# Attention queries and keys projected channels first, their bf16 parts sent to the stacks by 1152 small SBUF-to-SBUF DMAs

## The chip, the cores and the metric

The kernel runs on one core of one Trainium2 chip. The metric is the device time of one execution in microseconds (us), lower is better. A whole small language-model tower is one program: embedding and a recurrent mixer, then the block with the attention that is changed here, then a state-space block, then a mixture of experts. Only the second of these stages is touched.

## The reference, cut to what matters

The stage is an attention block with an MLP in parallel, over 8 sequences of 512 tokens with 192 channels, 12 heads of 16 channels:

```python
h = layernorm(x) * gamma1 + beta1
f = h @ w1.T + b1                      # 768 MLP channels, then q, k, v of 192 each
...
q, k, v = heads_of(f[768:])            # 12 heads of 16
a = softmax(q @ k.T / 4) @ v
y = concat(gelu(mlp), a) @ w2.T + b2
```

(The lines stand for the reference's second stage; in the kernel each sequence's rows are also weighted by the bands that the reference's router gives.) What matters is that every head needs a 512 by 512 product of queries and keys with a contraction of only 16 channels.

## The kernel before, in words

The kernel keeps float32 accuracy in the product of queries and keys with bf16 matmuls. A float32 value is split into three bf16 parts (high, middle, low; `split_qk`), and a head's product is one matmul over a stack of `STACK` = 96 rows: six pairs of parts (`PAIRS`) times 16 channels. For queries the six slots of the stack hold the parts 0,0,0,1,1,2, for keys 0,1,2,0,1,0. `qT` and `c_kT` hold the stacks of all 12 heads with channels on partitions and the 512 tokens along the free axis; row 96 of `qT` holds minus the row maximum (row 96 of `c_kT` is ones), so that the second product comes out with the maximum already subtracted.

The work goes by turns, one turn for each sequence t (B = 8). A turn has 48 steps n (`NS`). Step n does one `scores` matmul (L1134, keys by queries, read by ScalarE's exponential L1308) and, 20 steps ahead (`LEAD`), one `maxima` matmul (L1118, read by VectorE's row maximum L948). So from n = 28 on, the maxima are those of the next sequence: group 0 (heads 0 to 3) of sequence t+1 from n = 28, group 1 from n = 44, group 2 from n = 12 of the next turn. Between these matmuls TensorE is given the rest by hand-written tables of steps: the transposes of the normed input, the projections `qk` (L1081), the values (L1099), the product with the values `weigh` (L1145, after every fourth step), and the output projection of the sequence before (`out_part`, L1177 to L1182). `between(t)`, ahead of a turn, has the six MLP tiles (L1107) and the end of the sequence before. These parts share three PSUM banks in the order that `work_order` lists.

How the stacks are made before the change, for sequence t+1 within turn t:

- TensorE projects tokens first: `qk(t, j)` gives 128 tokens by 384 channels (queries and keys), four times a sequence, at n = 3, 6, 9, 12.
- VectorE splits each into three parts (`split_qk`, L925 to L931).
- GpSimd copies the parts into the slots of a stack of tokens (`stack`, L886 to L891, six copies for each j).
- TensorE transposes these (`stack_transpose`, L1091), four heads at a time: 24 groups of four a sequence, 8 of them at n = 16 to 23, 8 at n = 32 to 39, 8 in `between`.
- ScalarE copies the transposed queries (`q_copy`, L1283), VectorE the keys (`k_copy`, L936), from PSUM to `qT` and `c_kT`.

SyncE (SP, a queue that does nothing but issue DMAs, one after the other) has in the loop over turns only one DMA for each group: L845 puts the negated row maxima into row 96 of `qT`. `scores` waits for it at n = 0, 16 and 32.

Of the kernel before, what the change touches and what calls it, by code (L numbers as in the profile page):

```python
# [8 lines left out]
BF16 = mybir.dt.bfloat16  # L9
# [719 lines left out]
STACK = PAIRS * HD  # L729
LIVE_E = 8  # L730
# [6 lines left out]
def work_order(by_end=False):  # L737
# [5 lines left out]
    order = [("y", 0, c) for c in range(2)] + [("qk", 0, j) for j in range(J)]  # L743
    order += [("st", 0, g, j, w) for g in range(2) for j in range(J) for w in range(2)]
    order += [("v", 0, j) for j in range(J)] + [("mx", 0, 0)]
    for t in range(B + 1):
# [5 lines left out]
        if here:  # L752
            order += [("mlp", t, 3)] + [("st", t, 2, 0, w) for w in range(2)] + [("mlp", t, 4)]
        if prev:
            order += [("xa", t - 1, c) for c in range(2)]
        if here:
            order += [("st", t, 2, 1, w) for w in range(2)] + [("mlp", t, 5)]
            order += [("st", t, 2, j, w) for j in (2, 3) for w in range(2)]
        if not here:
            order += [("out", t - 1, k) for k in range(2)]  # L760
            continue
        if ahead:
            order += [("y", t + 1, c) for c in range(2)]
        qk = [("qk", t + 1, j) for j in range(J)] if ahead else []
        out = [("out", t - 1, k) for k in range(2)] if prev else []
        if by_end:
            order += qk[0:2] + out[0:1] + qk[2:4] + [("mx", t, 1)] + out[1:2]
        else:
            order += out[0:1] + qk[0:3] + out[1:2] + qk[3:4] + [("mx", t, 1)]
        if ahead:  # L770
            order += [("st", t + 1, 0, n // 2, n % 2) for n in range(6)]
        order.append(("at", t, 0))
        if ahead:
            order += [("st", t + 1, 0, n // 2, n % 2) for n in range(6, 8)] + [("v", t + 1, j) for j in range(J)]
        order.append(("mx", t, 2))
        if ahead:
            order += [("st", t + 1, 1, n // 2, n % 2) for n in range(7)]
        order.append(("at", t, 1))
        if ahead:
            order += [("st", t + 1, 1, 3, 1), ("mx", t + 1, 0)]  # L780
# [3 lines left out]
def read_by_act(key):  # L784
    return key[0] in ("y", "mlp", "xa") or key[0] == "st" and key[4] == 0


def moe_attention_ffn(kit, a, x1, bands, moe, ssm):

    nc = kit.nc  # L790
    with kit.phase() as ctx:
# [4 lines left out]
        parts = sb("parts", [P, 2, 3, 2 * C], BF16)  # L796
        rest = sb("rest", [P, 2 * C])
        stacked = sb("stacked", [P, J, 2, HEADS, STACK], BF16)
# [17 lines left out]
        (next_in, var_ready, rstd_ready, yn_ready, y_ready, qk_split, stack_ready, w_psum, w_by_act,  # L816
         w_by_dve, m_psum, m_read, mx_ready, mxT_ready, s_psum, e_ready, av_done, a_read, out_psum, o_read, h_done) = kit.sems(
            "c_next_in c_var_ready c_rstd_ready c_yn_ready c_y_ready c_qk_split c_stack_ready c_w_psum "
            "c_w_by_act c_w_by_dve c_m_psum c_m_read c_mx_ready c_mxT_ready c_s_psum c_e_ready c_av_done c_a_read "
            "c_out_psum c_o_read c_h_done")  # L820
        max_placed = [kit.sem(f"c_max_placed{g}") for g in range(G3)]
        order = work_order()
# [26 lines left out]
        def _(pool):  # L849
# [25 lines left out]
            def stack(t):  # L875

                for j in range(J):
                    pool.wait_ge(qk_split, t * J + j + 1)
                    if t > 0:
                        pool.wait_ge(w_psum, filled["st", t - 1, 2, j, 1])  # L880
                    kit.apart(pool)
                    hml = parts[:, j % 2].rearrange("p s (w h d) -> p w h s d", w=2, h=HEADS)
                    q_part, k_part = hml[:, 0], hml[:, 1]
                    qs = stacked[:, j, 0].rearrange("p h (s d) -> p h s d", s=PAIRS)
                    ks = stacked[:, j, 1].rearrange("p h (s d) -> p h s d", s=PAIRS)
                    pool.tensor_copy(qs[:, :, 0:3, :], q_part[:, :, 0:1, :].broadcast_to([P, HEADS, 3, HD]))  # L886
                    pool.tensor_copy(qs[:, :, 3:5, :], q_part[:, :, 1:2, :].broadcast_to([P, HEADS, 2, HD]))
                    pool.tensor_copy(qs[:, :, 5, :], q_part[:, :, 2, :])
                    pool.tensor_copy(ks[:, :, 0:3, :], k_part)
                    pool.tensor_copy(ks[:, :, 3:5, :], k_part[:, :, 0:2, :])  # L890
                    pool.tensor_copy(ks[:, :, 5, :], k_part[:, :, 0, :]).then_inc(stack_ready, 1)  # L891

            finish_y(0)
            stack(0)
            finish_y(1)
            for t in range(B):
                if t + 1 < B:
                    stack(t + 1)
                if t > 0:
                    finish_h(t - 1)  # L900
                if t + 2 < B:
                    finish_y(t + 2)
# [3 lines left out]
        def _(dve):  # L906
# [11 lines left out]
            def split_qk(t, j):  # L918

                key = ("qk", t, j)  # L920
                qk, hml = bank(key)[:, 0:2 * C], parts[:, j % 2]
# [10 lines left out]

            def k_copy(t, g, j):
                key = ("st", t, g, j, 1)
                dve.wait_ge(w_psum, filled[key])
                dve.tensor_copy(kT[0:STACK, 4 * g:4 * g + 4, j * P:(j + 1) * P],  # L936
                                bank(key)[0:STACK, :].bitcast(BF16)[:, 0:4 * P].rearrange("p (h n) -> p h n", h=4))\
                   .then_inc(w_by_dve, 1)
# [49 lines left out]
            def between(t):  # L988
                if t > 0:
                    over_sum(t - 1, 2)  # L990
                for j in range(J):
                    k_copy(t, 2, j)

            def turn(t):
                prev, ahead = t > 0, t + 1 < B
                for n in range(NS):
# [17 lines left out]
                    if ahead and 16 <= n < 24 and n % 2:  # L1014
                        k_copy(t + 1, 0, (n - 16) // 2)
                    if n == 22:
                        over_sum(t, 0)
                    if ahead and 24 <= n < 28:
# [3 lines left out]
                    if t + 2 < B and n == 28:  # L1022
                        norm_stats(t + 2)
                    if ahead and n in (33, 35, 37):
                        k_copy(t + 1, 1, (n - 32) // 2)
                    if n == 39:
                        over_sum(t, 1)
                    if ahead and n == 39:
                        k_copy(t + 1, 1, 3)
                    if t + 2 < B and n == 40:  # L1030
                        norm_apply(t + 2)
# [7 lines left out]
            for j in range(J):  # L1039
                split_qk(0, j)  # L1040
            norm_apply(1)
            for g in range(2):
                for j in range(J):
                    k_copy(0, g, j)
# [15 lines left out]
        def _(pe):  # L1060
# [14 lines left out]
            def qk(t, j):  # L1075
# [1936 lines left out]
```

## Time and profile before

| | |
|---|---|
| median of 3 runs | 2303.66 us (2293.92 to 2312.55) |
| the profiled execution's own time | 2317.06 us |
| its span in the trace | 2314.6 us |
| the changed stage in the span | from about 317 to 1041 us |
| TensorE matmul busy | 2050.8 us, 89% |
| TensorE weight load busy | 1312.5 us, 57% |
| VectorE busy | 1190.1 us, 51% |
| ScalarE busy | 798.5 us, 35% |
| GpSimd busy | 519.0 us, 22% |

Time that a DMA-issuing queue spends on issuing is not counted as busy, so SP has no line. A share of busy time is a mean over four stages with different limits; what the change is worth has to be read in its own stage. A matmul's busy time includes its way through the array, so that matmuls which start 0.22 us apart show 0.38 us each; costs on TensorE are therefore taken from start to start.

### The profile page before, as it was taken

Reading aid. Unit: us, or ns where it says so; the run is one execution under the profiler, and the core shown is the slowest. Engines: PE = TensorE matmul, PEld = TensorE weight load, DVE = VectorE, ACT = ScalarE, POOL = GpSimd, SP = SyncE. Lnnn points to the kernel's source line nnn. Section 1 sums busy time; section 2 is a strip of 40 time slices with the busy share of each in tenths; the row PEclk is TensorE's granted clock in tenths of the full one; section 3 lists DMA queues with packets and bytes.
Section 4 is the critical chain, followed back from the end, with each engine's and each line's share of the span. In section 5 each row is a group of like instructions: output and inputs, shape, how many; then the busy total and the mean of one; then the engine's idle time right before and its main releaser. Section 6 shows DMA issues by size and latency. Waiting matters only on the chain. (4 is left out here: it accounts for less than half of the span.)

```text
span 2314.6 us, 29806 instructions
## 1 busy us (share of the span) xinstructions
PE 2050.8 (89%) x10848; PEld 1312.5 (57%) x10848; DVE 1190.1 (51%) x2815; ACT 798.5 (35%) x1347; POOL 519.0 (22%) x718
## 2 busy tenths in 40 slices
PE   5996528899999999986999999879999999999997
PEld 2343413355455455443666666646556888888886
DVE  5887565665575575525667666534721222222221
ACT  2433003544544544545455445412111211111111
POOL 5200131132233134002111111110064223222222
PEclk9987558999999999997999999978999999999999
DMA  2600000000000000000000000020023122222311
GB/s 62 231 17 0 1 12 1 1 1 1 1 1 1 1 1 1 1 1 26 6 5 6 6 6 5 6 93 1 1 80 106 38 67 58 61 56 58 71 33 20
DMA packets 42131, 66.10 MB, mean 29 GB/s; under 512 B 10362, under 2 KB 34206, under 8 KB 39713
## 3 DMA queue, kind: packets, MB, share of 16 engines
q1 hardware_dynamic: 25858, 48.43, 6.3%
q0 software_dynamic: 16128, 15.76, 3.9%
q8 instruction: 87, 1.43, 0.3%
q14 instruction: 58, 0.48, 0.1%
HBM read 35.66 MB, written 30.03 MB: 28 GB/s over the span
## 5 line engine op out<-in xcount | busy, mean ns | idle before, releaser
L1308 ACT ACTIVATE e<-c_ps_s 128x512 f32<-128x512 f32 x384 | 220.6, 598 | 257.6 <-PE c_ps_s L1134 256.9
L948 DVE TENSOR_REDUCE row_max<-c_ps_m 128x1 f32<-128x512 f32 x384 | 255.2, 686 | 65.2 <-PE c_ps_m L1118 59.2
L2605 DVE TENSOR_TENSOR e_f<-e_ps_u,e_gate 128x512 f32<-128x512 f32 x120 | 83.0, 692 | 271.2 <-ACT e_gate L2887 179.1
L2406 POOL DMA_INDIRECT out<-m_o,m_row_of x80 | 125.7, 1572 | 281.9 <-issue 261.5
L1118 PE MATMUL c_ps_m<-c_kT,qT 96*128 96x512 bf16 x384 | 154.4, 403 | 27.6 <-DVE row_max L948 26.7
L1134 PE MATMUL c_ps_s<-qT,c_kT 97*128 97x512 bf16 x384 | 152.0, 399 | 23.8 <-DMA qT<-max_rows 14.0
L2822 PE MATMUL e_ps_o<-m_w,e_f 128*128 128x192 f32 x960 | 162.6, 326 | 0.9 <-DVE e_f L2605 0.9
L2822 PEld LDWEIGHTS e_ps_o<-m_w,e_f 128*128 128x128 f32 x960 | 158.1, 190 | 3.3 <-DVE e_f L2605 1.3
L2887 ACT ACTIVATE e_gate<-e_ps_g 128x512 f32<-128x512 f32 x120 | 71.7, 597 | 242.3 <-PE e_ps_g L2796 162.3
L2790 PE MATMUL e_ps_g<-m_xT,m_w 128*128 128x256 f32 x480 | 129.6, 392 | 1.0 <-DVE h L2437 1.0
L2790 PE MATMUL e_ps_u<-m_xT,m_w 128*128 128x256 f32 x480 | 123.2, 379 | 0.0
L2796 PE MATMUL e_ps_g<-m_xT,m_w 64*128 64x256 f32 x480 | 119.5, 389 | 0.0
L2800 PE MATMUL e_ps_u<-m_xT,m_w 64*128 64x256 f32 x480 | 119.5, 389 | 0.0
L1145 PE MATMUL c_ps_a<-e,v 128*32 128x512 f32 x768 | 110.5, 650 | 1.0 <-ACT e L1308 1.0
L1091 PEld LDWEIGHTS c_ps_w<-ident,stacked 128*96 128x96 bf16 x768 | 65.5, 133 | 75.7 <-issue 58.6
L2796 PEld LDWEIGHTS e_ps_g<-m_xT,m_w 64*128 64x128 f32 x480 | 85.0, 186 | 27.9 <-issue 19.9
L2790 PEld LDWEIGHTS e_ps_g<-m_xT,m_w 128*128 128x128 f32 x480 | 83.1, 190 | 28.4 <-issue 19.9
L2790 PEld LDWEIGHTS e_ps_u<-m_xT,m_w 128*128 128x128 f32 x480 | 91.2, 190 | 12.4
L1107 PE MATMUL c_ps_w<-yT,w 96*128 96x512 f32 x192 | 93.0, 615 | 2.1 <-ACT mlp L1290 2.1
L2613 DVE TENSOR_SCALAR m_o<-e_ps_o,m_w_of 128x192 f32<-128x192 f32 x80 | 29.7, 413 | 126.1 <-PE e_ps_o L2822 126.1
L1091 PE MATMUL c_ps_w<-ident,stacked 128*96 128x128 bf16 x768 | 77.5, 234 | 16.3 <-DVE c_kT L936 6.1
L1986 PE MATMUL d_ps_w<-d_y2T,wf 96*128 96x512 f32 x192 | 89.9, 614 | 0.9 <-ACT d_y2T L2055 0.9
(440 smaller groups left out, 4097.9 us busy)
## 6 DMA issues: line engine op xcount, KB each, us to landing
dealt<-x SPq DMA_DIRECT2D x8, 1290.0 KB, 15.1
m_x<-dealt SPq DMA_DIRECT2D x40, 258.0 KB, 2.7
m_w<-in_w13e SPq DMA_DIRECT2D x8, 1152.0 KB, 5.2
m_w<-in_w2e SPq DMA_DIRECT2D x8, 576.0 KB, 6.3
out<-h SPq DMA_DIRECT2D x8, 384.0 KB, 4.6
c_twice<-conv SPq DMA_DIRECT2D x16, 128.0 KB, 2.3
out<-m_o,m_row_of POOLq DMA_INDIRECT x80, 3.5
e_s<-in_s SPq DMA_DIRECT2D x1, 1152.0 KB, 5.0
```

The source lines that it names most:

```text
L948: dve.tensor_reduce(row_max[:, n // J, n % J:n % J + 1], ps_m[:, n % 2, :], AX_X, ALU.max)\
L1091: last = pe.transpose(out16[0:STACK, i * P:(i + 1) * P], stacked[:, j, w, 4 * g + i, :], kit.ident16[:, :])
L1107: last = pe.matmul(bank(key), w1[0:CH + c, c, m * P:(m + 1) * P], yT[0:CH + c, c, :], start=c == 0, stop=c == 1)
L1118: pe.matmul(ps_m[:, n % 2, :], qT[0:STACK, h, j * P:(j + 1) * P], kT[0:STACK, h, :], start=True, stop=True).then_inc(m_psum, 1)
L1134: pe.matmul(ps_s[:, n % 2, :], kT[:, h, kc * P:(kc + 1) * P], qT[:, h, :], start=True, stop=True).then_inc(s_psum, 1)
L1145: last = pe.matmul(ps_a[32 * i:32 * i + 32, :], v[:, t % 2, kc, 4 * g + i, :], e[:, (4 * grp + i) % LIVE_E, :], start=kc == 0, stop=kc == ...
L1308: act.activation(e[:, n % LIVE_E, :], ps_s[:, n % 2, :], ACT.Exp, scale=QSCALE).then_inc(e_ready, 1)
L2406: pool.indirect_dma_start(out=out_rows, out_offset=bass.IndirectOffsetOnAxis(ap=row_of[:, n % 2, r:r + 1], axis=0), in_=o[:, n % 2, r, :], ...
L2790: last = pe.matmul(dst[:, q % 2, k, :], w13e[:, u, w, here[k]], xeT[:, b, 0, :], start=first and k == 0, stop=not first and k == 1, skip_g ...
L2796: g_last = pe.matmul(ps_ge[:, q % 2, k, :], w13e[0:HALF, u, 2, here[k]], xeT[0:HALF, b, 1, :], start=first and k == 0, stop=not first and ...
L2800: u_last = pe.matmul(ps_ue[:, q % 2, k, :], w13e[HALF:P, u, 2, here[k]], xeT[HALF:P, b, 1, :], start=first and k == 0, stop=not first and ...
L2822: last = pe.matmul(ps_oe[:, b, r, 0:C], fe[:, b, m, r * P:(r + 1) * P], w2e[:, u, m, :], start=m == 0, stop=m == IT - 1)
```

## The change

The projection of queries and keys is turned round: the weights are the stationary side, the 512 tokens stream. `qk(t, g)` gives, for a group g of four heads, 64 query channels on partitions 0 to 63 and 64 key channels on partitions 64 to 127, for all 512 tokens. There are three such groups, so three calls a sequence where there were four. The columns of the weight are sorted for this in `lay_out`, on the host. The split gives three parts of 128 by 512. A head's 16 channels of a part are then 16 partitions of `parts`, and a slot of a stack is 16 partitions of `qT` or `c_kT`; SP copies one to the other by DMA: for each head 6 slots of queries and 6 of keys, so 48 DMAs of 16 partitions by 512 bf16 for a group, 144 a sequence, 1152 in all. GpSimd's `stack`, TensorE's `stack_transpose`, and the copies `q_copy` and `k_copy` are gone. The end of the output projection moves from n = 10 to 14 to n = 18 to 23, `norm_stats` from n = 28 to n = 8, `norm_apply` from n = 40 to n = 15, and the first `between` goes ahead of the first maxima.

```diff
+QUERY_SLOTS = ((0, 1, 2), (3, 4), (5,))
+KEY_SLOTS = ((0, 3, 5), (1, 4), (2,))
+STACK_LOADS = 2 * PAIRS * 4
...
+            def parts_to_stacks(t, g):
+
+                sp.wait_ge(qk_split, t * G3 + g + 1)
+                if t > 0:
+                    sp.wait_ge(s_psum, (t - 1) * NS + (g + 1) * GS)
+                for i in range(4):
+                    q_rows, k_rows = slice(i * HD, (i + 1) * HD), slice(P // 2 + i * HD, P // 2 + (i + 1) * HD)
+                    for s in range(3):
+                        for at in QUERY_SLOTS[s]:
+                            sp.dma_start(qT[at * HD:(at + 1) * HD, 4 * g + i, :], parts[q_rows, g, s, :])\
+                              .then_inc(stack_in[g], 16)
+                        for at in KEY_SLOTS[s]:
+                            sp.dma_start(kT[at * HD:(at + 1) * HD, 4 * g + i, :], parts[k_rows, g, s, :])\
+                              .then_inc(stack_in[g], 16)
+
+            def maxima_to_queries(t, g):
+                sp.wait_ge(mxT_ready, t * G3 + g + 1)
+                sp.dma_start(qT[STACK:STACK + 1, 4 * g:4 * g + 4, :], max_rows[:, g, :]).then_inc(max_placed[g], 16)
+
+            for g in range(G3):
+                parts_to_stacks(0, g)
+            maxima_to_queries(0, 0)
             for t in range(B):
-                for g in range(G3):
-                    sp.wait_ge(mxT_ready, t * G3 + g + 1)
-                    sp.dma_start(qT[STACK:STACK + 1, 4 * g:4 * g + 4, :], max_rows[:, g, :]).then_inc(max_placed[g], 16)
+                ahead = t + 1 < B
+                maxima_to_queries(t, 1)
+                if ahead:
+                    parts_to_stacks(t + 1, 0)
+                maxima_to_queries(t, 2)
+                if ahead:
+                    parts_to_stacks(t + 1, 1)
+                    maxima_to_queries(t + 1, 0)
+                    parts_to_stacks(t + 1, 2)
             sp.wait_ge(next_in, 16 * len(loads))
...
-            def split_qk(t, j):
+            def split_qk(t, g):
...
-                if t * J + j >= 2:
-                    dve.wait_ge(stack_ready, t * J + j - 1)
+                if t > 0:
+                    dve.wait_ge(stack_in[g], t * STACK_LOADS * 16)
...
-                    if ahead and n in (3, 6, 9, 12):
+                    if ahead and n in (3, 6, 9):
                         split_qk(t + 1, n // 3 - 1)
-                    if prev and n in (7, 14):
-                        o_copy(t - 1, n // 7 - 1)
+                    if prev and n == 7:
+                        o_copy(t - 1, 0)
+                    if t + 2 < B and n == 8:
+                        norm_stats(t + 2)
...
             def maxima(t, n):
                 h, j = n // J, n % J
                 if n % GS == 0:
-                    pe.wait_ge(*reads(("st", t, n // GS, 3, 0)))
-                    pe.wait_ge(*reads(("st", t, n // GS, 3, 1)))
+                    pe.wait_ge(stack_in[n // GS], (t + 1) * STACK_LOADS * 16)
```

On SP the place of the maxima among the rest shows the new order. In the loop over turns it held, before, nothing but the 24 DMAs of the maxima:

```order
L841 DMA neg_a<-in_a_log 128x6
L845 DMA qT<-max_rows 1x16x128 x24
```

Now, at the seam of the first sequence's stacks and those of the next (a `DMA qT<-parts` or `DMA c_kT<-parts` copies one slot of one head's stack):

```order
L847 DMA qT<-parts 16x512
L850 DMA c_kT<-parts 16x512
L855 DMA qT<-max_rows 1x16x128 x2
L847 DMA qT<-parts 16x512 x3
L850 DMA c_kT<-parts 16x512 x3
L847 DMA qT<-parts 16x512 x2
L850 DMA c_kT<-parts 16x512 x2
```

Each DMA of maxima now has a block of 48 copies before it, and the first one all 144 of the first sequence.

On TensorE, ahead of a middle turn (`between`) and its first matmuls of scores and maxima, before (L1107 MLP tiles, L1145 values, L1155 and L1163 transposes of the sequence before, L1091 the stacks):

```order
L1107 MATMUL c_ps_w<-yT,w 128x512 x2
L1091 MATMUL c_ps_w<-ident,stacked 96x128 x8
L1107 MATMUL c_ps_w<-yT,w 128x512 x2
L1163 MATMUL c_ps_w<-ident,xa 96x128 x8
L1091 MATMUL c_ps_w<-ident,stacked 96x128 x8
L1107 MATMUL c_ps_w<-yT,w 128x512 x2
L1091 MATMUL c_ps_w<-ident,stacked 96x128 x16
L1134 MATMUL c_ps_s<-qT,c_kT 128x512
L1118 MATMUL c_ps_m<-c_kT,qT 128x512
```

and now, with the lines of the changed kernel (L1083 MLP tiles, L1138 the transposes, L1109 scores, L1093 maxima):

```order
L1083 MATMUL c_ps_w<-yT,w 128x512 x4
L1138 MATMUL c_ps_w<-ident,xa 96x128 x8
L1083 MATMUL c_ps_w<-yT,w 128x512 x2
L1109 MATMUL c_ps_s<-qT,c_kT 128x512
L1093 MATMUL c_ps_m<-c_kT,qT 128x512
```

The 32 transposes of the stacks are gone from this place; the MLP tiles and the rest stand as they did.

On TensorE again, steps n = 9 to 13 of a turn, now (L1120 is the product with the values, L1068 the third projection, L1100 the transpose of the maxima):

```order
L1120 MATMUL c_ps_a<-e,v 32x512 x4
L1068 MATMUL c_ps_w<-yT,w 128x512 x2
L1109 MATMUL c_ps_s<-qT,c_kT 128x512
L1093 MATMUL c_ps_m<-c_kT,qT 128x512
...
L1120 MATMUL c_ps_a<-e,v 32x512 x4
L1100 MATMUL c_ps_w<-ident,neg_max 16x128
```

Before, the second half of the output projection and a fourth projection stood between these scores and maxima:

```order
L1177 MATMUL c_ps_w<-w_mlp,mlp 128x192 x4
L1134 MATMUL c_ps_s<-qT,c_kT 128x512
L1118 MATMUL c_ps_m<-c_kT,qT 128x512
L1180 MATMUL c_ps_w<-w_mlp,mlp 128x192 x2
L1182 MATMUL c_ps_w<-w_att,xaT 128x192 x2
```

That half is now found at n = 18 to 23.

## Rows read from the trace of the kernel before

**Rows 1.** Windows view, one turn; columns: length, busy of PE, PEld, DVE, ACT, POOL, PEclk, DMA.
```profile
636.00:721.00 85.00, 77.81 (x440) 41.16 (x441) 53.83 (x116) 42.36 (x76) 22.96 (x38) 0.96 0.00 1
```

**Rows 2.** Waits view, 300 to 1060 us: total, times, longest.
```profile
PE c_ps_m L1118 <- DVE row_max L948: 26.7, 35, 1.8
PE c_ps_s L1134 <- DMA qT<-max_rows: 14.0, 9, 1.8
```

**Rows 3.** Timeline of ScalarE: table load at the start of turns 0 and 7.
```profile
382.77 1.28 ACT L1308 ACT_TABLE_LOAD   x1
...
969.00 1.28 ACT L1308 ACT_TABLE_LOAD   x1
```

**Rows 4.** Timeline of TensorE, turn 3: start, length, what, [idle before <-releaser].
```profile
636.23 0.38 PE L1134 MATMUL c_ps_s<-qT,c_kT 97*128 97x512 bf16 x1
...
654.66 1.46 PE L1177 MATMUL c_ps_w<-w_mlp,mlp 128*128 128x192 f32 x8
...
664.21 0.38 PE L1134 MATMUL c_ps_s<-qT,c_kT 97*128 97x512 bf16 x1
...
665.21 0.39 PE L1091 MATMUL c_ps_w<-ident,stacked 128*96 128x128 bf16 x4
665.43 0.38 PE L1134 MATMUL c_ps_s<-qT,c_kT 97*128 97x512 bf16 x1
...
679.86 0.38 PE L1118 MATMUL c_ps_m<-c_kT,qT 96*128 96x512 bf16 x1
...
682.16 0.38 PE L1134 MATMUL c_ps_s<-qT,c_kT 97*128 97x512 bf16 x1
...
685.84 0.58 PE L1134 MATMUL c_ps_s<-qT,c_kT 97*128 97x512 bf16 x1 [1.63 <-DMA qT<-max_rows]
...
691.49 0.38 PE L1134 MATMUL c_ps_s<-qT,c_kT 97*128 97x512 bf16 x1
...
700.72 0.39 PE L1118 MATMUL c_ps_m<-c_kT,qT 96*128 96x512 bf16 x1 [1.15 <-DVE row_max L948]
...
704.29 0.38 PE L1134 MATMUL c_ps_s<-qT,c_kT 97*128 97x512 bf16 x1
...
704.73 1.88 PE L1107 MATMUL c_ps_w<-yT,w 96*128 96x512 f32 x4
...
719.55 0.61 PE L1091 MATMUL c_ps_w<-ident,stacked 128*96 128x128 bf16 x8
...
721.20 0.38 PE L1134 MATMUL c_ps_s<-qT,c_kT 97*128 97x512 bf16 x1
```

**Rows 5.** Timeline of VectorE, turn 3: first and last operation of a split, and norm_stats' first.
```profile
648.58 0.56 DVE L925 CAST parts<-c_ps_w 128x384 bf16<-128x384 f32 x1 [0.60 <-PE c_ps_w L1081]
...
650.30 0.56 DVE L931 TENSOR_TENSOR parts<-rest,parts 128x384 bf16<-128x384 f32 x1
...
681.33 1.14 DVE L115 BATCH_NORM_STATS2 c_stats<-x 128x6 f32<-128x192 f32 x4
```

**Rows 6.** Timeline of SP: second and last of seven loads in a row, then a pair.
```profile
317.95 0.41 SPq L841 DMA_DIRECT2D wz<-in_wz  x1
...
320.30 0.43 SPq L841 DMA_DIRECT2D neg_a<-in_a_log  x1
...
1120.10 0.46 SPq L1530 DMA_DIRECT2D c_twice<-conv  x1
1120.60 0.60 SPq L1531 DMA_DIRECT2D c_twice<-conv  x1
```

**Rows 7.** Source views of SP's L845 and L283: issue ns min/median/max; landing in us.
```profile
L845 SPq DMA_DIRECT2D qT<-max_rows x24: 502/503/625, 367.7 to 1006.8; - x24
...
DMA to landing us min/median/max: 1.6/1.6/1.7
...
L283 SPq DMA_DIRECT2D dealt<-x x8: 335/1246/1257, 77.0 to 83.9; - x8
```

**Rows 8.** Source view of VectorE's L925: duration ns, first and last start.
```profile
L925 DVE CAST parts<-c_ps_w x32: 550/558/559, 327.7 to 913.1; 128x384 bf16<-128x384 f32 x32
```

More of the change, by code:

```diff
@@ L795, in moe_attention_ffn @@
         yT = sb("yT", [CH + 1, 2, T])
-        parts = sb("parts", [P, 2, 3, 2 * C], BF16)
-        rest = sb("rest", [P, 2 * C])
-        stacked = sb("stacked", [P, J, 2, HEADS, STACK], BF16)
+        parts = sb("parts", [P, G3, 3, T], BF16)
+        rest = sb("rest", [P, T])
         qT = sb("qT", [STACK + 1, HEADS, T], BF16)
@@ L821, in moe_attention_ffn @@
         max_placed = [kit.sem(f"c_max_placed{g}") for g in range(G3)]
+        stack_in = [kit.sem(f"c_stack_in{g}") for g in range(G3)]
         order = work_order()
@@ L873, in finish_h @@
                 pool.tensor_tensor(kit.h[:, blocks, :], kit.h[:, blocks, :], o[:, :, :], ALU.add).then_inc(h_done, 1)
[L875 to L891, printed above, removed]
             finish_y(0)
-            stack(0)
             finish_y(1)
             for t in range(B):
-                if t + 1 < B:
-                    stack(t + 1)
+                if t + 2 < B:
+                    finish_y(t + 2)
                 if t > 0:
                     finish_h(t - 1)
-                if t + 2 < B:
-                    finish_y(t + 2)
             finish_h(B - 1)
@@ L1073, in y_transpose, with qk @@
                 last.then_inc(w_psum, 1)
-            def qk(t, j):
-                key = ("qk", t, j)
-                if j == 0:
+            def qk(t, g):
+                key, here = ("qk", t, g), slice(MLP + g * P, MLP + (g + 1) * P)
+                if g == 0:
                     pe.wait_ge(*reads(("y", t, 1)))
@@ L1080, in qk @@
                 for c in range(2):
-                    last = pe.matmul(bank(key)[:, 0:2 * C], yT[0:CH + c, c, j * P:(j + 1) * P],
-                                     w1[0:CH + c, c, MLP:MLP + 2 * C], start=c == 0, stop=c == 1)
-                last.then_inc(w_psum, 1)
-            def stack_transpose(t, g, j, w):
-                key = ("st", t, g, j, w)
-                pe.wait_ge(stack_ready, t * J + j + 1)
-                free(key)
-                out16 = bank(key).bitcast(BF16)
-                for i in range(4):
-                    last = pe.transpose(out16[0:STACK, i * P:(i + 1) * P], stacked[:, j, w, 4 * g + i, :],
-                                        kit.ident16[:, :])
+                    last = pe.matmul(bank(key), w1[0:CH + c, c, here], yT[0:CH + c, c, :], start=c == 0, stop=c == 1)
                 last.then_inc(w_psum, 1)
@@ L1239, in turn @@
                         max_transpose(t, 2)
-                    if ahead and 32 <= n < 40:
-                        if n == 39:
-                            att_transpose(t, 1)
-                        stack_transpose(t + 1, 1, (n - 32) // 2, n % 2)
-                    elif n == 39:
+                    if n == 39:
                         att_transpose(t, 1)
@@ L1250, in _ @@
                 y_transpose(0, c)
-            for j in range(J):
-                qk(0, j)
-            for g in range(2):
-                for j in range(J):
-                    for w in range(2):
-                        stack_transpose(0, g, j, w)
+            for g in range(G3):
+                qk(0, g)
             for j in range(J):
                 values(0, j)
+            between(0)
             for n in range(LEAD):
@@ L1262, in _ @@
             for t in range(B):
-                between(t)
+                if t > 0:
+                    between(t)
                 turn(t)
@@ L1313, in between @@
                     att_copy(t - 1, 2)
-                for m in range(1, 4):
+                for m in range(1, 5):
                     hidden(t, m)
-                q_copy(t, 2, 0)
-                hidden(t, 4)
                 if t > 0:
@@ L1333, in turn @@
                         att_copy(t, n // 16 - 1)
-                    if ahead and n in (16, 18, 20, 22):
-                        q_copy(t + 1, 0, (n - 16) // 2)
-                    if ahead and n in (32, 34, 36, 38):
-                        q_copy(t + 1, 1, (n - 32) // 2)
             for c in range(2):
                 y_copy(0, c)
-            for g in range(2):
-                for j in range(J):
-                    q_copy(0, g, j)
             for t in range(B):
```

99 lines of the change are left out of this document (28 added, 71 removed).

## The prediction

> **What bounds the kernel now.** I read the windows of one turn first, then the waits, then the timelines of TensorE, VectorE and SP. In a turn of 85.0 us TensorE is busy for 77.8 us, VectorE for 53.8, ScalarE for 42.4, GpSimd for 23.0, and the DMA engines for next to nothing [rows 1]. The waits agree: what TensorE waits for in the whole stage is small, 26.7 us for row maxima and 14.0 us for the DMAs of the maxima, each 1.6 to 1.8 us long [rows 2]. So TensorE's instruction stream sets the length of a turn; GpSimd's copies are not on the path at all. Turn 0 starts at 382.77 and turn 7 at 969.00 [rows 3]: seven turns start to start take 586.2 us, 83.7 each; the turn of [rows 4] takes 721.20 - 636.23 = 85.0.
>
> The resource that the change loads is one that is idle now: SP. What a DMA costs there is its issue. In a run of seven small and middling loads the second starts at 317.95 and the seventh at 320.30, so one is issued every 0.47 us, whatever its size [rows 6]. The two SBUF-to-SBUF copies of a pair start 0.50 us apart, and the second itself takes 0.60 [rows 6]. The DMA of maxima, alone on the queue, takes 0.50 us to issue and lands 1.6 us after its issue [rows 7].
>
> **What the change takes away.** On TensorE 24 groups of four transposes a turn. The 16 inside the turn cost 0.22 us each, from 665.21 to the next matmul at 665.43 [rows 4]: 3.5 us. The 8 in `between` cost more since they wait for copies: the last two pairs take 721.20 - 719.55 = 1.65 us, the two pairs before them by the same row about 0.85 each [rows 4], in all 3.4 us. So `between` shrinks from 721.20 - 704.73 = 16.5 us to 13.1 [rows 4]. The projection is even: four calls at 384 columns were 1536 columns, three at 512 are the same. VectorE's four splits of 2.2 us (648.58 to 650.30, and the 0.56 of the last less overlap) become three of about 2.8 us (a third more columns) [rows 5]; its 12 key copies, ScalarE's 12 query copies and GpSimd's stacks go, and none of them was the bound. If this were all, a turn would be about 5 us shorter.
>
> **What it adds: a queue.** Call p the time from one issue to the next on SP. A group of stacks is 48 issues: 48p, and lands 1.6 us after the last [rows 7]. Two waits decide when it may start and when it must be there. `parts_to_stacks(t+1, g)` waits for the scores of group g of sequence t, since it overwrites their stack: it can't begin before n = 15, 31, 47. `maxima` asks for groups 0 and 1 at n = 28 and n = 44: only 13 steps later. In the old turn, 13 steps are 679.86 - 664.21 = 15.7 us from n = 15 to n = 28, and 700.72 - 682.16 = 18.6 us from n = 31 to n = 44 (8 transposes and the wait at n = 32 among them) [rows 4]. Against this stand 48 x 0.47 = 22.6 us at the least. Both waits are therefore lost, and during them SP is the bound of the turn. Group 2 has from n = 47 to n = 12 of the next turn, more than 13 + 20 us, and is in time up to p = 0.65.
>
> I take p = 0.50: between the run of loads (0.47) and the duration that the second copy SBUF to SBUF has (0.60), and what both the start-to-start of that pair and the lone L845 show. The ends that I keep are 0.40 (the lone issue without its gap, and a bit for smaller shapes; the second load's own duration is 0.41 [rows 6]) and 0.65 (0.60 and a gap of 0.05 as between the loads). With p = 0.50 a group takes 24.0 us to issue.
>
> The turn, from its first scores:
> - n = 0 to 15. Before 664.21 - 636.23 = 28.0 us [rows 4]. Four parts of the output projection leave (1.3 us each by starts; the row at 654.66 is one, busy 1.46): -5.3. The stretch is then close to VectorE's own work: 16 row maxima, three splits, norm_stats (about 1.7 us, its first operations 1.14 [rows 5]) moved here, and the third split now stands right ahead of three row maxima with nothing on TensorE to cover it. I give 3 back: 25.7. Then the maxima of group 1 are issued first, 0.9 with their path: 26.6.
> - Issue of group 0 and landing: 24.0 + 1.6 = 25.6. TensorE, with 18 us of work from n = 16 to 28, stands about 7 of them.
> - From the maxima matmul of n = 28 to the first issue of group 1. SP has the maxima of group 2 ahead of it, and these need the row maximum of n = 28 first (the negation stands behind it on VectorE), a transpose, a copy. In the old turn from 679.86 to 685.84 less 1.63, so 4.3 us [rows 4], with norm_stats in it that is now gone; but TensorE has just idled. After the wait at 685.84 its matmuls show 0.58 where they showed 0.38, and 0.38 again from 691.49 [rows 4]: some 5.5 us at the lower of the clock's levels (1.2 for 2.4 GHz). With weigh at that level I take 5.1.
> - Issue of group 1 and landing: 25.6. TensorE has 10 to 12 us of work to n = 44, and stands about 13.
> - From n = 44 to the end of n = 47: before 704.29 - 700.72 = 3.6, and 1.7 more for the lower clock after the long stop: 5.3. `between`: 13.1.
> Sum 26.6 + 25.6 + 5.1 + 25.6 + 5.3 + 13.1 = 101.3 us, against 85.0. Two of the six terms are 48p, so a turn moves by 96 us per us of p.
>
> Seven turns: 7 x 101.3 = 709, less 3.5 for turn 0, which has no output projection of a sequence before and so is shorter to n = 15: 705.6 against 586.2 [rows 3], +119. Turn 7 makes no stacks and stays.
>
> **The start.** The first split begins at 327.7 [rows 8] and is done at 330.5. Then SP issues 144 copies before it comes to the maxima of group 0: 330.5 + 72.0 = 402.5, and their DMA lands 1.6 later, 404.1. The first scores wait for it; before they stood at 382.4 (the table load at 382.77 stands behind their first) [rows 3]. That is +22. The six MLP tiles that stand now ahead of the maxima are hidden beside this. In all +141 us. In the profiled execution, 2317 + 141 = 2458; it is 13 us over the median of the runs, so I give 2304 + 141 = 2445. The whole in p: 96 x 7 + 144 = 816 us per us.
>
> **A rule against this.** The trace has every issue of SP at 0.4 us or over [rows 6, 7]. The Trainium skill (DMA: Bandwidth & Descriptors, section "Anatomy of one DMA") says that of a DMA's fixed cost of about 2 us the dispatch by the sequencer is some 50 ns, and that completion latency, not setup, makes the rest. The page tells this of the path through GpSimd. By it, an estimate from that page, 48 copies would be issued in 2.4 us and the stacks be there long before they are asked for. No row here shows such an issue; the price of it follows from the first rival.
>
> **Rivals.**
> 1. The stacks arrive in time (faster). If issues in a long run of equal small copies overlap, so that p is under about 0.22, TensorE never waits at n = 28 or 44. A turn is then 85.0 - 3.5 - 3.4 and some 2 us of VectorE given back: 80.6, seven of them save 31 us, and the first scores come about 16 us earlier: 2257 us. The whole breaks even at p = 0.50 - 141 / 816 = 0.33. For it speaks that the loads before go to or from HBM or are larger; against it that small loads in a row also cost 0.47 and a lone small copy 0.50 [rows 6, 7].
> 2. The queue backs up. L283 shows 1.25 us an issue where large clears follow one another [rows 7]. If 16 rows of 1 KB each on the same few partitions were as slow, SP alone would take 144 x 1.25 = 180 us a turn; seven turns 1260 and the start 130 more: about 3100 us. Against it: these clears are 1290 KB each and the copies 16 KB. A milder case, p = 0.8, is 2445 + 245 = 2690.
> 3. SP is as cheap as 0.33 to 0.40 in long runs: 2306 to 2363 us. The bound is the same but half of its cost is paid back by what was removed.
>
> **How the numbers follow.** A single measurement of this kernel tells about 1% from no change. I give my forecast, the turn bound by SP at p from 0.40 to 0.65, 0.80: 2445 with its own ends 2445 - 82 = 2363 and 2445 + 122 = 2567. Rival 1 with all p under 0.33 has 0.06, rival 2 0.08, rival 3 0.06, of which a third (the part below 2327) lies within 1%. Ends of 2350 and 2565 leave about 2 in 10 outside. Faster by over 1%: 0.06; within 1%: 0.02; slower: 0.92.
>
> **What would show it.** SP's timeline must have 48 issues in a row every 0.50 us, three such blocks a turn. The waits must name the DMA to the stacks for the maxima matmul: 14 times, 7 and 13 us long. Turns start 101 us apart, the first at about 404. TensorE's granted clock must fall in these waits and stay low a few us after. I am wrong if a block of 48 takes under 17 us or over 31 us, if the wait at n = 44 isn't longer than that at n = 28, or if the state-space and expert stages change by more than a few us.

## The result, and the profile after

The changed kernel takes 2578.45 us, median of 10 runs (2569.87 to 2585.01); the kernel before, beside it, 2307.95. The ratio is 1.118, with a 95% interval of 1.115 to 1.121: 270 us slower. I had forecast 2445 with a range of 2350 to 2565. The direction was right, the size was not: 137 us were foreseen (against the median of 2307.95) and 270 came, 13 us outside the range. (The 141 of the prediction is against its own base of 2304.)

The whole difference is in the changed stage: the first scores start 38.5 us later (420.92 for 382.44), the seven turns take 812.8 us for 586.2, and all that follows takes 1343.7 for 1345.9. The windows of one turn of the kernel after, the counterpart of [rows 1] (same columns):

```profile
750.00:866.00 116.00, 74.67 (x339) 34.24 (x339) 47.34 (x100) 36.94 (x63) 11.96 (x14) 0.82 0.08 21
```

A turn has 116 us where it had 85.0. Every engine does less than before: TensorE 74.7 us for 77.8, VectorE 47.3 for 53.8, ScalarE 36.9 for 42.4, GpSimd 12.0 for 23.0. The granted clock has fallen to 0.82 and the DMA engines are busy 8%. So nothing that computes is the bound, and the engines that move data are not either. The waits of the stage name the rest, the counterpart of [rows 2]:

```profile
PEld c_ps_m L1093 <- DMA c_kT<-parts: 285.3, 17, 21.9
PE c_ps_m L1093 <- DMA c_kT<-parts: 278.1, 17, 21.5
PE c_ps_s L1109 <- DMA qT<-max_rows: 41.2, 17, 28.0
```

The second row is TensorE's own wait (the first is the same time seen by the weight load): 278 us for the copies to the stacks, where no such wait was. Of its 17 waits two (30.3 us) stand ahead of the first turn, 14 (244 us) at n = 28 and n = 44 of the seven turns, and one of 3.6 us at n = 12 of the last turn. In the third, 28.0 us of the 41.2 are a single wait, that of the first scores. Where in a turn they stand is seen in TensorE's timeline, turn 3 of the kernel after (the first is turn 0), to be held against [rows 4]:

```profile
757.03 1.88 PE L1083 MATMUL c_ps_w<-yT,w 96*128 96x512 f32 x4
...
769.94 0.38 PE L1109 MATMUL c_ps_s<-qT,c_kT 97*128 97x512 bf16 x1
...
787.02 0.39 PE L1093 MATMUL c_ps_m<-c_kT,qT 96*128 96x512 bf16 x1 [1.05 <-DVE row_max L944]
...
794.18 0.38 PE L1093 MATMUL c_ps_m<-c_kT,qT 96*128 96x512 bf16 x1 [2.55 <-DVE row_max L944]
...
798.04 0.38 PE L1109 MATMUL c_ps_s<-qT,c_kT 97*128 97x512 bf16 x1
...
830.90 0.61 PE L1093 MATMUL c_ps_m<-c_kT,qT 96*128 96x512 bf16 x1 [13.89 <-DMA c_kT<-parts]
...
868.07 0.61 PE L1093 MATMUL c_ps_m<-c_kT,qT 96*128 96x512 bf16 x1 [21.00 <-DMA c_kT<-parts]
```

The rows are the first MLP tile of `between`, n = 0, the maxima of n = 9 and n = 12, the scores of n = 15, and the maxima of n = 28 and n = 44. TensorE stands 13.9 and 21.0 us. Both matmuls that end a wait run at 0.61 us for 0.38: the clock is at its lower level by then, as the matmul after the wait in [rows 4] was (the granted clock is 0.50 from 830.90 to 835.20, and 1.00 from 798.04 to 817.00, ahead of the wait). And SP's timeline, its issues from 343 us on (12 copies, one head) and around the maxima:

```profile
343.16 1.85 SPq L847 DMA_DIRECT2D qT<-parts  x3
345.06 1.85 SPq L850 DMA_DIRECT2D c_kT<-parts  x3
346.95 1.23 SPq L847 DMA_DIRECT2D qT<-parts  x2
348.22 1.22 SPq L850 DMA_DIRECT2D c_kT<-parts  x2
349.48 0.59 SPq L847 DMA_DIRECT2D qT<-parts  x1
350.12 0.59 SPq L850 DMA_DIRECT2D c_kT<-parts  x1
350.75 1.85 SPq L847 DMA_DIRECT2D qT<-parts  x3
...
797.91 0.52 SPq L855 DMA_DIRECT2D qT<-max_rows  x1
...
798.53 1.80 SPq L847 DMA_DIRECT2D qT<-parts  x3
...
829.02 0.59 SPq L850 DMA_DIRECT2D c_kT<-parts  x1
...
834.93 0.52 SPq L855 DMA_DIRECT2D qT<-max_rows  x1
```

Twelve copies take 350.75 - 343.16 = 7.59 us: p is 0.632 us, 0.59 of issue and 0.04 between. A group is issued from 798.53 to 829.61 and lands, 1.8 us after its last issue begins, at 830.8; the matmul starts at 830.90. That is the whole chain. A block of 48 takes 30.2 to 31.4 us, not always 48 x 0.632 = 30.3: 25 of the 1152 issues took 0.3 to 1.1 us longer than the rest.

### The profile page after: what moved, and what is told of

Its sections match the earlier page's. It is cut to its first block and busy times, and to the rows that moved or that the text cites. A ratio compares the mean times of both kernels' runs of the same rounds, so it can differ in the third digit from the quotient of the medians.

```text
span 2577.5 us, 28707 instructions
## 1 busy us (share of the span) xinstructions
PE 2020.8 (78%) x10048; PEld 1251.7 (49%) x10048; DVE 1140.3 (44%) x2687; ACT 754.3 (29%) x1251; POOL 428.9 (17%) x526
## 5 line engine op out<-in xcount | busy, mean ns | idle before, releaser
L1093 PE MATMUL c_ps_m<-c_kT,qT 96*128 96x512 bf16 x384 | 168.6, 440 | 307.6 <-DMA c_kT<-parts 278.1
L1093 PEld LDWEIGHTS c_ps_m<-c_kT,qT 96*128 96x128 bf16 x384 | 40.8, 107 | 376.1 <-DMA c_kT<-parts 285.3
L1109 PE MATMUL c_ps_s<-qT,c_kT 97*128 97x512 bf16 x384 | 161.8, 424 | 52.3 <-DMA qT<-max_rows 41.2
L1120 PE MATMUL c_ps_a<-e,v 128*32 128x512 f32 x768 | 124.6, 727 | 1.0 <-ACT e L1259 1.0
L1109 PEld LDWEIGHTS c_ps_s<-qT,c_kT 97*128 97x128 bf16 x384 | 38.9, 102 | 132.7 <-ACT e L1259 77.4
L124 POOL TENSOR_TENSOR c_rstd<-c_var_eps,minus_half 128x4 f32<-128x4 f32 x8 | 8.1, 1016 | 569.0 <-DVE c_var_eps L120 569.0
L1083 PE MATMUL c_ps_w<-yT,w 96*128 96x512 f32 x192 | 92.3, 620 | 0.0
```

The lines of the kernel that those rows point to most:

```text
L1083: last = pe.matmul(bank(key), w1[0:CH + c, c, m * P:(m + 1) * P], yT[0:CH + c, c, :], start=c == 0, stop=c == 1)
L1093: pe.matmul(ps_m[:, n % 2, :], qT[0:STACK, h, j * P:(j + 1) * P], kT[0:STACK, h, :], start=True, stop=True).then_inc(m_psum, 1)
L1109: pe.matmul(ps_s[:, n % 2, :], kT[:, h, kc * P:(kc + 1) * P], qT[:, h, :], start=True, stop=True).then_inc(s_psum, 1)
L1120: last = pe.matmul(ps_a[32 * i:32 * i + 32, :], v[:, t % 2, kc, 4 * g + i, :], e[:, (4 * grp + i) % LIVE_E, :], start=kc == 0, stop=kc == ...
```

## The experiments

The theory after the result: a fixed price of 0.63 us an issue, serial on SP, against two windows of the turn (n = 15 to 28, n = 31 to 44). Rivals: the copies are paced by what they move or by shared DMA engines; the matmuls wait for something else in the change. A time without a range is of a single execution.

**one_head**: all but a quarter of the copies left out.

```diff
-                for i in range(4):
+                for i in range(4 if t == 0 else 1):
                     q_rows, k_rows = slice(i * HD, (i + 1) * HD), slice(P // 2 + i * HD, P // 2 + (i + 1) * HD)
```

> Leaves work out: from the second sequence on, only one of the four heads of a group has its stack copied (12 copies a group and sequence instead of 48); the first sequence is copied whole. Theory (the turn is bound by 48 issues of 0.63 us on SP, twice a turn): the queue has 7.6 us of issues against 18 and 11 us of room, so no maxima matmul waits for a copy; a turn falls from 116 to about 81 us, and the whole by 7 x 35 = 245 us from about 2579 to about 2333 us. Rival (the matmuls wait on something that the copies' number does not set, such as the landing or the moved normalisation): the turn stays above 100 us, over 2470 us in all.

Measured: 2297.83 us, 36 less than expected. In its trace the only waits for copies are the two ahead of the first turn; the first scores stand at 419.60 and those of the last turn at 958.53, so the seven turns take 77.0 us each, where I took 81. This is the price of everything in the change but the queue: a turn is 6.7 us shorter than the 83.7 of the seven old ones (8 less than the 85.0 of [rows 4]), where the prediction's rival 1 had 80.6, 4.4 less than 85.0.

**quarter_bytes**: the same number of copies, a quarter of the bytes.

```diff
+                tok = T if t == 0 else T // 4
...
-                            sp.dma_start(qT[at * HD:(at + 1) * HD, 4 * g + i, :], parts[q_rows, g, s, :])\
+                            sp.dma_start(qT[at * HD:(at + 1) * HD, 4 * g + i, 0:tok], parts[q_rows, g, s, 0:tok])\
```

> Leaves work out: from the second sequence on each copy moves 128 of the 512 tokens (4 KB for 16 KB), in the same 48 copies a group. Theory (a fixed price of 0.63 us for an issue whatever its size): same pitch of 0.63 us, same time as the changed kernel within 10 us, about 2579. Rival (the copies are paced by what they move, the queue being filled as fast as it drains): the pitch falls to the 0.47 us of the small loads or below, and the time by 7 x 96 x 0.16 = 108 us or more, to about 2470 or less.

Measured: 2573.42 us. The source view of its query copies (duration in ns min/median/max) gives the same median as the changed kernel's, and the same landing:

```profile
L848 SPq DMA_DIRECT2D qT<-parts x576: 507/589/1557, 329.1 to 1247.4; - x192
...
DMA to landing us min/median/max: 1.6/1.8/3.1
```

One is issued every 0.632 us, as before the edit. The price is that of an issue, not of its bytes. The rival on bytes falls.

**two_queues**: the fourth head of each group goes by GpSimd's queue.

```diff
-                for i in range(4):
+                for i in range(3):
...
+            def last_head(t, g):
+                pool.wait_ge(qk_split, t * G3 + g + 1)
+                if t > 0:
+                    pool.wait_ge(s_psum, (t - 1) * NS + (g + 1) * GS)
+                for i in (3,):
...
+                            pool.dma_start(qT[at * HD:(at + 1) * HD, 4 * g + i, :], parts[q_rows, g, s, :])\
+                              .then_inc(pool_in[g], 16)
```

> The fourth head of each group is copied by GpSimd's queue, the other three by SP (36 and 12 copies). Theory (serial issue on SP): SP needs 36 x 0.63 = 22.8 us for a group, GpSimd, if an issue costs it 1.0 to 1.6 us, 12 to 19 us beside it, and the turn is 2 x 7.6 us shorter: 101 us, the first scores 23 us earlier, in all 2579 - 106 - 23 = 2450 us. Rival (the copies are limited by the shared DMA engines): no more than 20 us is won, 2560 or more.

Measured: 2449.07 us. A turn is 101.1 us by SP's DMAs of maxima (624.67 to 725.81), 15 less than 116.1, the mean of the changed kernel's seven turns, and the first scores come 22.8 us earlier (398.08). The same bytes go through the same DMA engines; only the issuing is shared, and what SP was spared is what the turn won. GpSimd's part was not as expected in one point: an issue costs it 0.48 us, not 1.0 or more:

```profile
L909 POOL DMA_DIRECT2D qT<-parts x144: 484/487/639, 328.0 to 1091.9; - x144
```

**bounce**: the parts go to HBM and come back, one load for a slot of all four heads.

```diff
+                sp.wait_ge(parts_out[g], (t + 1) * 16)
                 if t > 0:
                     sp.wait_ge(s_psum, (t - 1) * NS + (g + 1) * GS)
+                for w, dst, slots in ((0, qT, QUERY_SLOTS), (1, kT, KEY_SLOTS)):
+                    for s in range(3):
+                        for at in slots[s]:
+                            sp.dma_start(dst[at * HD:(at + 1) * HD, 4 * g:4 * g + 4, :],
+                                         away[t % 2, g, w, :, :, s, :].rearrange("i d n -> d i n"))\
                               .then_inc(stack_in[g], 16)
+
+            def parts_away(t, g):
+                sp.wait_ge(qk_split, t * G3 + g + 1)
+                sp.dma_start(away[t % 2, g].rearrange("w i d s n -> (w i d) s n"), parts[:, g]).then_inc(parts_out[g], 16)
```

The stores are issued as soon as the split is done, in the turn before the stacks are free, so only 12 loads stand in the window.

> The parts of a group go to HBM in one store as soon as they are split, and each of the 12 slots of a group's stack comes back in one load for all four heads, so SP issues 13 DMAs a group instead of 48 and only the 12 loads wait for the scores. Theory: 12 x 0.6 + 2.5 us to land is 10 us, in time for n = 28 and just for n = 44; a turn of 81 to 84 us, first scores at about 365 us: about 2275 us, faster than both kernels. Rival (the way over HBM is slow or backs up with 64 rows a load): each group takes over 20 us and the time is above 2350.

Measured: 2247.21 us (2239.01 to 2249.35); ratio to the kernel before 0.973, 0.968 to 0.978. It is faster than both kernels, and 28 us faster than I expected. Its timeline of SP:

```profile
564.47 2.87 SPq L848 DMA_DIRECT2D qT<-qk_away  x6
567.38 2.77 SPq L848 DMA_DIRECT2D c_kT<-qk_away  x6
...
601.43 7.16 SPq L854 DMA_DIRECT2D qk_away<-parts  x2
```

Twelve loads of 64 KB take 5.7 us of the queue, and no maxima matmul waits for them in any turn. A turn has 76.8 us (DMA of maxima at 654.59 and at 731.35), the same as one_head, with the whole work done. Of the 70 us between the two profiled spans (2314.6 and 2244.7) the seven turns have 48.8 and the earlier first scores (362.23 for 382.44) 20.2.

**bounce48**: bounce with 48 loads a group, each of the changed kernel's shape (the lines are cut, and against bounce).

```diff
-                            sp.dma_start(dst[at * HD:(at + 1) * HD, 4 * g:4 * g + 4, :],
-                                         away[t % 2, g, w, :, :, s, :].rearrange("i d n -> d i n"))\
+                                sp.dma_start(dst[at * HD:(at + 1) * HD, 4 * g + i, :], away[t % 2, g, w, i, :, s, :])\
```

> As bounce, but the stacks come back from HBM in 48 copies a group of 16 rows of 1 KB, the same shape and size as the changed kernel's copies; only the source differs (HBM for SBUF). Theory 1 (the 0.63 us belong to a copy from SBUF to SBUF): the pitch is the 0.47 us of loads from HBM, a group takes 22.6 + 2 us, the maxima at n = 28 and 44 wait again, turn 116 - 2 x 7.4 = 101 us, in all about 2579 - 7 x 15 - 22 = 2452 us. Theory 2 (0.63 us belongs to long runs of copies of 16 rows): pitch 0.63, time about that of the changed kernel, 2570 to 2590 us. In both the turn stays SP's.

Measured: 2450.99 us. SP's timeline, one head (12 loads):

```profile
692.27 1.45 SPq L849 DMA_DIRECT2D qT<-qk_away  x3
...
697.92 1.34 SPq L849 DMA_DIRECT2D qT<-qk_away  x3
```

12 issues in 5.65 us, p = 0.471. Same destination, rows and bytes; on SP the source alone makes 0.47 or 0.63. This names the step that failed (below). It also prices a second value of p: the turn is 100.7 us (DMA of maxima at 632.39 and at 733.13) for 0.16 us less, 15.4 us where 96 x 0.161 is 15.5.

**norm_late**: the statistics moved off n = 8.

```diff
-                    if t + 2 < B and n == 8:
-                        norm_stats(t + 2)
-                    if t + 2 < B and n == 15:
-                        norm_apply(t + 2)
+                    if t + 2 < B and n == 17:
+                        norm_stats(t + 2)
+                    if t + 2 < B and n == 25:
+                        norm_apply(t + 2)
```

> The changed kernel with norm_stats back from n = 8 to n = 17 and norm_apply from n = 15 to n = 25, into the time in which TensorE waits for copies. Theory (the stretch n = 0 to 15 was 28.1 us for the 25.7 that I took since VectorE, with norm_stats in it, holds up the maxima of n = 9 and 12): about 2 us less in each of six turns, 2579 - 12 = 2567 us. Rival (the stretch is long for the three wider splits alone): within 4 us of 2579.

Measured: 2573.49 us, ratio 1.114 (1.109 to 1.119), which overlaps the changed kernel's interval. The wait of the maxima at n = 12 falls from 2.55 only to 2.23 us and the mean turn from 116.1 to 115.6 us. My theory of this term falls. VectorE's timeline around n = 12 shows what holds it:

```profile
784.97 0.69 DVE L928 CAST parts<-c_ps_w 128x512 bf16<-128x512 f32 x1 [1.51 <-PE c_ps_w L1068]
785.74 0.69 DVE L930 TENSOR_TENSOR rest<-c_ps_w,parts 128x512 f32<-128x512 f32 x1
786.52 0.43 DVE L932 CAST parts<-rest 128x512 bf16<-128x512 f32 x1
787.02 0.69 DVE L934 TENSOR_TENSOR parts<-rest,parts 128x512 bf16<-128x512 f32 x1
787.63 1.94 DVE L944 TENSOR_REDUCE row_max<-c_ps_m 128x1 f32<-128x512 f32 x3
```

VectorE had been idle for 1.51 us before the third split, so neither norm_stats nor the output holds up n = 12: it is the third split itself, 2.7 us that stand ahead of the row maxima. norm_stats has only the 0.3 us between 2.55 and 2.23. The matmul of n = 12 starts at 788.46, when the first of them is done.

**bounce_norm_late**: the same edit on bounce.

> bounce with the normalisation moved as in norm_late. Here no slack of SP covers the moved work. Theory: the wait at n = 12 goes (2 us a turn), VectorE has room at n = 17 to 25 beside the output projection; 6 x 2 = 12 us less than bounce, about 2235 us. Rival (the work only moves the wait): the same as bounce, 2247 us.

Measured: 2263.01 us (2258.66 to 2265.17), 16 slower than bounce. A turn has 78.8 us by the DMAs of maxima at 702.88 and 781.67. The profiled spans agree: the seven turns take 550.8 us for bounce's 537.5. Where there is no slack of SP, n = 17 to 25 is worse for this work than n = 8 and 15; the expectation had the sign wrong.

**first_maxima**: the first sequence's maxima ahead of its third group.

```diff
-            for g in range(G3):
-                parts_to_stacks(0, g)
+            parts_to_stacks(0, 0)
+            parts_to_stacks(0, 1)
             maxima_to_queries(0, 0)
+            parts_to_stacks(0, 2)
```

> The changed kernel, but SP issues the DMA of the first sequence's maxima before that sequence's third group of copies. Theory: the first scores no longer stand behind 48 copies and start at about 397 us instead of 421, but SP idles until the maxima are there, the third group lands at about 427 us, and the maxima of n = 12 wait for it where they stood at 437 before: 10 us are won, about 2569 us. Rival (the whole of the first wait is won): 24 us, about 2555.

Measured: 2565.41 us, ratio 1.109 (1.104 to 1.114): 13 us less. The first scores start at 397.45 (420.92 before the edit), and TensorE's timeline has a new wait of 9.97 us at the maxima of n = 12:

```profile
397.45 0.61 PE L1110 MATMUL c_ps_s<-qT,c_kT 97*128 97x512 bf16 x1 [2.63 <-DMA qT<-max_rows]
...
431.44 0.59 PE L1094 MATMUL c_ps_m<-c_kT,qT 96*128 96x512 bf16 x1 [9.97 <-DVE row_max L945]
```

The copies of the first sequence's third group, issued from 396.17, land at about 427.9. The maxima of n = 12 do not wait for them directly. VectorE does: its third split overwrites the parts that they read, and it starts when they have landed.

```profile
427.95 0.69 DVE L929 CAST parts<-c_ps_w 128x512 bf16<-128x512 f32 x1 [10.91 <-DMA c_kT<-parts]
```

The split, 2.7 us, and a row maximum follow, and the matmul starts at 431.44. So of the 23.5 us won at the first scores the first turn gives back 8.6 (125.26 for 116.69), by another chain than the one that the theory gave.

**half_half** and **half_half_2**: two heads by SP, two by GpSimd (`range(3)` and `(3,)` of two_queues become `range(2)` and `(2, 3)`); in the second, GpSimd takes the copies ahead of the rest of the normalisation (the lines are against half_half):

```diff
+            rstd_of(1)
             for g in range(G3):
                 last_head(0, g)
...
                 if t + 2 < B:
-                    finish_y(t + 2)
+                    rstd_of(t + 2)
                 if t + 1 < B:
                     last_head(t + 1, 0)
+                if t + 2 < B:
+                    finish_y(t + 2)
```

> Two heads of each group are copied by SP, two by GpSimd's queue (24 and 24 copies, nothing left out). Two_queues showed GpSimd issuing such a copy every 0.48 us. Theory (two fixed windows against the slower queue's 24 x 0.63 + 1.8 = 17 us): group 0 is just in time at n = 28, group 1 has 11 us of room and makes the maxima of n = 44 wait about 6 us, a turn is 77 + 6 + 1 to 2 for the lower clock = 84 to 85 us, the first scores start at 421 - 46 = 375 us: 2579 - 7 x 31.5 - 46 = 2312 us, the time of the kernel before within 15 us. Rival (two queues with twice the traffic slow each other, or the windows are not what decides): above 2350.

Measured: 2374.18 us, ratio 1.029 (1.026 to 1.032): 62 over the expectation. I had treated GpSimd as free, and its queue is in order too. Its timeline: the copies of group 0 begin at 711.34, behind the normalisation, when SP's began at 699.46.

```profile
709.33 1.93 POOL L888 TENSOR_TENSOR y<-y,bands 128x96 f32<-128x96 f32 x4 [0.44 <-issue]
711.21 0.19 POOL L889 COPY y<-bands 128x4 f32<-128x4 f32 x1
711.34 1.56 POOL L909 DMA_DIRECT2D qT<-parts  x3
```

> Half_half took 2374 us where 2312 were expected; in its trace GpSimd's copies of group 0 began 11 us after SP's, behind the rest of the normalisation, and ahead of the first turn its 72 copies stood before the reciprocal root that VectorE waited for. Here GpSimd computes that root first and the rest of the normalisation after the copies of group 0. Theory (the order on GpSimd's queue was the cause): the wait at n = 28 (6 us a turn) goes, the turn falls from 93.4 to about 87 us, the first scores move from 398 to about 377 us, in all about 2311 us. Rival (two queues slow each other, the order is beside the point): 2365 us or more.

Measured: 2341.79 us (2336.29 to 2345.59), ratio 1.018 (1.011 to 1.024). The order was about half of what was missing, 32 of 62 us: the wait at n = 28 is gone from turn 1 on, a middle turn falls from 93.4 to 88.7 us, the first scores move from 397.63 to 374.24. Of the 31 us over the expectation 11 lie behind the last of the seven turns, where nothing was changed (that part took 1337.0 us in half_half's profile and 1347.9 in this one, and between these two in all the others); the seven turns gave 22.4 us where 7 x 6.4 = 45 were expected. Most of this is the wait at n = 44, 9.2 us for the 6 I had, because GpSimd comes to group 1 only at 696.42, 8 us behind SP (688.42). The y times gamma and y times beta operations that it has to finish before stand 6 us apart there, and 4 us in half_half (the last row):

```profile
679.25 1.70 POOL L885 TENSOR_TENSOR y<-y,gamma 128x768 f32<-128x768 f32 x1
686.99 1.69 POOL L887 TENSOR_TENSOR y<-y,beta 128x768 f32<-128x768 f32 x1 [6.04 <-issue]
...
696.42 1.51 POOL L911 DMA_DIRECT2D qT<-parts  x3
...
707.20 1.69 POOL L885 TENSOR_TENSOR y<-y,beta 128x768 f32<-128x768 f32 x1 [4.07 <-issue]
```

No run was made for this gap, but the traces at hand order it. A drain stands in the kernel between the two operations, and another further on in GpSimd's part. The idle time at a drain goes with the number of copies that GpSimd has issued since the drain before: 0.14 us for none (the changed kernel, bounce), 1.13 for 12 and 2.11 for 24 (two_queues), 4.07 for 48 (half_half), 6.04 for 72 (half_half_2), about 0.08 us a copy. So a copy on GpSimd's queue costs 0.48 us when it is issued and some 0.08 at the next drain. Why the drain takes longer stays open.

## Why the prediction was right and wrong, step by step

**The bound**: right. SP bounds the turn from n = 15 to n = 28 and from n = 31 to n = 44; the waits are where they were put, the one at n = 44 the longer (21.0 to 13.9). Group 2 is late once, by 3.6 us: the last turn has no projections and comes to n = 12 sooner. One reading of the kernel before was loose: the 35 waits for row maxima were 0.8 us on average, with 1.8 the longest; only those for the DMA, 1.6 on average, were of the size that I gave.

**The price p**: the step that failed, "I take p = 0.50 ... both the start-to-start of that pair and the lone L845 show". It is 0.632. The right row had been on the page: the second copy of the pair, 0.60 [rows 6], was the first issue behind another from SBUF to SBUF. Its start 0.50 after the first told the price of the first, which is cheaper after idling (in that trace the eight first copies of such pairs took 0.46 us in the median and the eight second ones 0.60; in the changed kernel most blocks begin with one of 0.51 to 0.54 among issues of 0.59). The run of loads at 0.47 was another kind: bounce48 shows that the same 16 rows cost 0.471 from HBM and 0.632 from SBUF. By my own 816 us for 1 us of p, 0.132 is 108 us. The profiled spans differ by 2577.5 - 2314.6 = 263 us where 141 were foreseen, so 122 were missing, and this is most of them. The end of 0.65 for p held, and with p = 0.632 alone the forecast would have been 2445 + 108 = 2553, inside the range. What put the time outside is the rest, for which the range had no room: 14 us of the next paragraphs, and some 11 because I took 13 us off for the profiled execution of the kernel before, which was that much over the median, where that of the changed kernel was at its median (2579.19 and 2578.45). A block of 31.1 us is also just over the 31 that I had named as a sign of being wrong.

**The turn beside p**: with p = 0.632 my sum gives 26.6 + 31.9 + 5.1 + 31.9 + 5.3 + 13.1 = 113.9 us; measured 116.1. From n = 44 to `between` 873.11 - 868.07 = 5.0 (I had 5.3), `between` 769.94 - 757.03 = 12.9 (13.1), n = 28 to the first copy of group 1 836.10 - 830.90 = 5.2 (5.1), n = 15 to the first copy of group 0 0.5 (0.9), the two blocks with their landing 32.4 and 32.0 (31.9): all within 0.5. The stretch that failed is n = 0 to 15: 798.04 - 769.94 = 28.1 us, where I had 25.7. The 3 us that I gave back for VectorE are there (waits of 1.05 and 2.55 us at n = 9 and 12, where [rows 4]'s turn has one of 0.58). What I left out is the clock after the second of them: from the maxima of n = 12 to the scores of n = 15 the changed kernel takes 3.86 us at a granted clock of 0.57, and a turn of one_head 2.38 for the same work at 1.00. That is 1.5 of the 2.4 us. Turn 0 was to be 3.5 us shorter and was not (116.7): its n = 0 to 15 took 29.4 us, where 22.2 were foreseen, in part at the lower clock (a projection of four matmuls takes 3.78 us there for 1.88). In quarter_bytes, where TensorE has the same work and runs it at the full clock, this stretch took 24.7.

At p = 0.632 my sum for the seven turns is 7 x 113.9 - 3.5 = 794, and 812.8 were measured: 18.8 short, all of it in n = 0 to 15.

**The start**: right in kind. First scores at 420.92, +38.5; at p = 0.632 the sum gives +22 + 144 x 0.132 = +41. SP's first copy starts at 327.64, 2.9 us before the 330.5 that I took, since the splits of the first sequence begin sooner. The 18.8, less these 2.5 and the 2.2 us that the rest of the program was shorter, are the 14 that make up the 122 with p.

**The rule against**: the Trainium skill (DMA: Bandwidth & Descriptors, "Anatomy of one DMA") has some 50 ns of dispatch. An issue takes SP 0.47 or 0.63 us and GpSimd 0.48, so the figure, read as the price of an issue as I read it for this rival, holds for neither queue in these runs. The page also has a DMA's fixed cost the same for any size; with it agrees that an issue's price and the landing do not hang on the bytes (quarter_bytes: 0.589 us and 1.8 us for 4 KB as for 16).

**The rivals**: rival 1 (copies that arrive in time) did not come true for this kernel. Its price, 2257 us, is close to what bounce takes, 2247, in part by luck: the first scores come 20 us earlier where I had 16, and the seven turns save 49 us where I had 31. Rival 2, the queue that backs up, did not happen: the landing stayed at 1.8 us (median; 3.1 the longest) through blocks of 48.

**A kernel that is better than both**: bounce, 2.7% faster than the kernel before. The projection turned round, GpSimd's stacks and 24 groups of transposes gone, are worth 7 us a turn (76.8 against 83.7 on average); it was the way in which the parts travelled that cost 39 (116.1 against 76.8).

## What to carry to other kernels

A DMA queue is an engine with a bill: count the issues, multiply by the price of one of the same kind (source and destination memory) taken from behind another in a run, and hold this against the window between the wait that lets the block begin and the first reader, not against the span. If it doesn't fit, fewer and larger transfers can pay more than a second queue (2247 us against 2342 here), and a store that has no wait can be taken out of the window. Ahead of sharing the block with a second engine's queue, read what else that engine has in order, since its copies stand behind it.

## What the runs showed of the hardware that I had not expected

- An issue on SP costs 0.632 us for a copy SBUF to SBUF and 0.471 for the same shape from HBM, in runs of 48 (why was not tried); 4 KB or 16 KB a copy makes no difference, nor do 16 or 64 rows from HBM (12 loads of 64 KB in 5.7 us, 0.47 each).
- GpSimd issues the same SBUF-to-SBUF copy in 0.48 us, less than SP; but its next drain then takes some 0.08 us more for each copy issued since the last one (0.14 us for none, 6.04 for 72).
- A way over HBM (384 KB out, 768 KB back for a group) landed 2.3 to 2.4 us after its issues and was nowhere waited for.
